# A sparse-attention stage with its batch set-up in another order

## Chip, cores and metric

The kernel runs on one core of a Trainium2 chip. The metric is the device time in microseconds of one execution, the median of several runs. Engines are named as in the profile: PE is the matmul engine (TensorE), DVE VectorE, ACT ScalarE, POOL GpSimd, SP the queue that issues DMAs.

## What is computed

The whole kernel is a two-layer decoder over x of shape 4 x 1024 x 256: attention, expert and feed-forward stages with layer norms between them. The change lies in one stage, a sparse attention with 16 heads of 16. Its reference, cut to what matters:

```python
q = _rope(x @ Wq, HD); k = _rope(x @ Wk, HD); v = x @ Wv
ck = einsum('bnkd,k->bnd', k in blocks of 16 + pe, wk_comp)   # 64 compressed keys
cv = einsum('bnkd,k->bnd', v in blocks of 16 + pe, wv_comp)
sc = einsum('bhsd,bhnd->bhsn', q4, ck4) * SCALE
a_comp = masked softmax of sc
imp = sc.mean(axis=(1, 2))          # importance of each block
top_idx = top_k(imp, 2)             # 2 blocks, the first 8 keys of each: 16 selected
a_sel = masked softmax of the scores against the selected keys
a_win = masked softmax of the scores within a window of 64
out = g[...,0:1]*out_comp + g[...,1:2]*out_sel + g[...,2:3]*out_win
return out @ Wo + bo
```

## The kernel before

Everything is one program of stages written by hand for each engine, in plain program order: an engine does its list from top to bottom, and semaphores (`wait_ge`, `then_inc`) order the engines among each other. The stage `sparse_attention` loops over b, the 4 batches of 1024 tokens. All its data are in on-chip memory; no DMA takes part in the loop. A batch has a set-up and a loop of slots.

The set-up. PE projects q and k in eight parts (L1443, w q and w k, banks of `S_` and `T_` in turn), ACT copies each raw part out (L1611), PE swaps pairs of rows of it by a product (L1451), and DVE makes the rotary embedding of it (L1758 to L1763, tiles `qT` and `kr`, which the profile calls nsa_kT). ACT copies x by halves between (L1614, L1616). Then PE computes v and the gate logits in eight token tiles (L1465), two banks in turn, so that the third waits until ACT has emptied the first (L1626, L1627). ACT writes `keo`, the keys multiplied by the parity of their head, in eight activations (L1622); POOL needs them for each slot's key tile. DVE sums q over all tokens (L1768), weights and sums the keys by blocks (L1771, L1774) and adds the position term (L1776), once for each half c of the features; `kw_prod` is its scratch tile. PE multiplies the sums of q with the compressed keys (L1472, the importance), then transposes all keys to token order (L1480), which ACT copies out (L1632). DVE takes the two largest (L1787, L1790), PE spreads their positions over the partitions (L1484), and DVE compares them with the token numbers into `picks` (L1798) and into the mask (L1801). With `picks` PE makes the compressed and selected values (L1489, with pe in L1490; 8 products of 256 columns) and the selected keys (L1494; 16 products of 16 columns). The trace shows each product of 32-bit numbers as two. ACT moves compressed values into both value tiles (L1637) and selected keys into `kcomp` (L1639), and scatters `kcomp` by parity into both key tiles (L1646, semaphore kc_split); DVE takes the selected values of its own heads (L1816).

The loop. A batch has 8 tiles of 128 tokens and 4 groups of heads, so 32 slots. A slot is software-pipelined: PE makes the scores of pair c (L1514, L1518), the transposes of c-1 (L1532, L1536), the weighting of c-2 (L1543 to L1552) and turns back c-3 (L1563); DVE finds the maxima (L1831) and subtracts (L1843); ACT takes exponentials (L1650) and copies. POOL copies q, keys, values and mask of a token tile (L1724 to L1731, semaphore tile_copied). The first slot's scores need the key tiles; the compressed and selected values are first read by the weighting in the third slot, and the bank `O_` is first written by L1563 in the fourth.

## Time and profile before

| | |
|---|---|
| median of 3 runs | 4777.89 us (4775.39 to 4782.72) |
| the profiled execution | 4782.34 us, span 4780.5 us |
| PE busy | 3847.8 us (80%) |
| DVE busy | 3213.6 us (67%) |
| ACT busy | 2027.6 us (42%) |
| POOL busy | 489.6 us (10%) |
| mean granted PE clock | 0.845 |

The stage of the change runs from about 2170 to 3065 us of the span; the busy shares above are means over all stages and say little of it. A batch begins every 225 us or so: about 56 us from one batch's last slot to the next batch's first, the rest slots. A granted clock of 1.00 is 2.4 GHz, 0.50 is 1.2 GHz.

In the timelines below a row tells the start, the time busy, the engine, the line and operation, what is written and read, and in brackets how long the engine had been idle before it and what released it. Instructions of one line that follow each other are merged into a row.

### The profile page before, as it was taken

How to read it: one execution, taken by the hardware profiler on the slowest of the kernel's cores; microseconds unless marked ns; L12 is line 12 of the kernel's file. 1: busy time of each engine (PE TensorE's matmuls, PEld its weight loads, DVE VectorE, ACT ScalarE, POOL GpSimd, SP SyncE). 2: the span in 40 equal slices, each digit the busy share in tenths (PEclk: the TensorE clock that was granted, in tenths of full speed). 3: DMA queues.
4: the chain of work that ended last, by engine and by line, in shares of the span. 5: the costliest groups of instructions: out<-in, count | busy, mean ns of one | idle time of the engine just before them, and what ended most of it. 6: DMA issues, size and time to landing. Idle time of an engine off the chain costs nothing. (4 is left out here: it accounts for less than half of the span.)

```text
span 4780.5 us, 64134 instructions
## 1 busy us (share of the span) xinstructions
PE 3847.8 (80%) x19294; PEld 2538.8 (53%) x19310; DVE 3213.6 (67%) x7451; ACT 2027.6 (42%) x4467; POOL 489.6 (10%) x631
## 2 busy tenths in 40 slices
PE   6566666666676647678989888899998999999999
PEld 3354444454454434344555555434444777777776
DVE  4999999999999983876767676634445333333333
ACT  5344444444444413874655555556553111111112
POOL 1111111111111111111000001101110000000000
PEclk7667666666667657998989999999999999999999
DMA  0000000000000002000000000000003000000001
GB/s 20 6 8 9 7 10 7 7 8 7 10 7 9 7 6 70 1 22 10 1 1 1 1 1 1 23 0 0 0 0 132 9 9 8 2 10 9 9 5 66
DMA packets 53046, 62.70 MB, mean 13 GB/s; under 512 B 6319, under 2 KB 34657, under 8 KB 52016
## 3 DMA queue, kind: packets, MB, share of 16 engines
q1 hardware_dynamic: 50672, 58.53, 3.6%
q0 software_dynamic: 1024, 0.28, 0.2%
q8 instruction: 110, 1.80, 0.2%
q14 instruction: 152, 1.25, 0.1%
q10 hardware_dynamic: 1088, 0.84, 0.1%
HBM read 42.83 MB, written 16.25 MB: 12 GB/s over the span
## 5 line engine op out<-in xcount | busy, mean ns | idle before, releaser
L2698 DVE TENSOR_TENSOR mesa_far_products<-mesa_far_products 128x128 f32<-128x128 f32 (+22 forms) x656 | 400.6, 611 | 3.3
L2690 DVE TENSOR_TENSOR mesa_far_products<-mesa_U 128x1760 f32<-128x1760 f32 (+3 forms) x224 | 402.1, 1795 | 0.0
L1831 DVE TENSOR_REDUCE nsa_top<-nsa_scores 128x4 f32<-128x256 f32 (+2 forms) x384 | 181.8, 529 | 151.3 <-PE nsa_scores L1518 133.7
L2139 PE MATMUL mesa_bank<-mesa_identity,mesa_k_beta 128*128 128x128 f32 x64 | 21.2, 434 | 282.0 <-ACT mesa_solution L2289 282.0
L2181 PE MATMUL mesa_bank<-mesa_v,mesa_weights 128*128 128x16 f32 x1024 | 184.6, 323 | 74.9 <-DVE mesa_weights L2627 57.0
L2181 PEld LDWEIGHTS mesa_bank<-mesa_v,mesa_weights 128*128 128x128 f32 x1024 | 182.4, 271 | 110.7 <-DVE mesa_weights L2627 84.4
L2130 PE MATMUL mesa_bank<-mesa_kk,all_x 128*128 128x136 f32 x1024 | 205.0, 360 | 41.6 <-issue 33.7
L2114 PE MATMUL mesa_bank<-mesa_log_f_upto,mesa_after 128*128 128x512 f32 x256 | 225.3, 978 | 6.1 <-ACT all_x L2341 5.2
L2341 ACT ACTIVATE all_x<-mesa_bank 128x512 f32<-128x512 f32 x128 | 76.0, 597 | 361.4 <-DVE mesa_weights L2627 333.4
L2130 PEld LDWEIGHTS mesa_bank<-mesa_kk,all_x 128*128 128x128 f32 x1024 | 185.8, 259 | 61.6 <-issue 59.2
L2198 PE MATMUL mesa_bank<-mesa_identity,mesa_o_normed 128*128 128x128 f32 x64 | 21.8, 444 | 227.2 <-POOL mesa_o_normed L2517 227.2
L509 ACT ACTIVATE ffn_hidden_b<-ffn_hidden_b,ffn_row_scales 128x256 f32<-128x256 f32 x128 | 65.0, 508 | 327.3 <-DVE ffn_hidden_b L567 327.3
L509 ACT ACTIVATE ffn_hidden_a<-ffn_hidden_a,ffn_row_scales 128x256 f32<-128x256 f32 x128 | 64.9, 507 | 323.1 <-DVE ffn_hidden_a L567 323.1
L1843 DVE TENSOR_TENSOR nsa_prob<-nsa_scores,nsa_top 128x384 f32<-128x384 f32 (+2 forms) x512 | 192.0, 434 | 4.4
L2351 ACT COPY mesa_A<-mesa_bank 128x272 f32<-128x272 f32 x256 | 162.3, 634 | 73.3 <-PE mesa_bank L2130 69.7
L770 PE MATMUL slot_bank<-slot_slots,slot_whhT 128*128 128x512 f32 x384 | 175.3, 592 | 0.0
L567 DVE TENSOR_TENSOR ffn_u<-ffn_u,ffn_bank 128x256 f32<-128x256 f32 x128 | 53.9, 421 | 164.8 <-PE ffn_bank L418 164.8
L2139 PEld LDWEIGHTS mesa_bank<-mesa_identity,mesa_k_beta 128*128 128x128 f32 x64 | 9.2, 202 | 288.6 <-issue 168.5
L1650 ACT ACTIVATE nsa_prob<-nsa_prob 128x1088 f32<-128x1088 f32 x128 | 142.2, 1111 | 40.8 <-DVE nsa_prob L1843 38.4
L2334 ACT ACTIVATE mesa_log_f_upto<-mesa_upto,mesa_log_f 128x128 f32<-128x128 f32 x512 | 153.1, 387 | 0.8
L1656 ACT COPY nsa_probT<-nsa_turned 128x512 f32<-128x512 f32 x256 | 138.3, 589 | 21.0 <-PE nsa_turned L1532 11.7
L1532 PE MATMUL nsa_turned<-nsa_identity,nsa_prob 128*128 128x128 f32 x1024 | 146.8, 289 | 0.0
(492 smaller groups left out, 9692.2 us busy)
## 6 DMA issues: line engine op xcount, KB each, us to landing
x_out<-all_x SPq DMA_DIRECT2D x16, 512.0 KB, 7.0
all_x<-x_out SPq DMA_DIRECT2D x15, 512.0 KB, 7.3
mesa_x_chunk<-in_x SPq DMA_DIRECT2D x32, 128.0 KB, 2.5
mesa_x_residual<-in_x SPq DMA_DIRECT2D x32, 128.0 KB, 2.5
x_out<-mesa_wo_out SPq DMA_DIRECT2D x32, 128.0 KB, 2.2
x_out<-ffn_x_tile SPq DMA_DIRECT2D x7, 512.0 KB, 3.1
ffn_h_w<-in_h1T SPq DMA_DIRECT2D x3, 1024.0 KB, 11.2
ffn_h_w<-in_h2T SPq DMA_DIRECT2D x3, 1024.0 KB, 15.9
```

Of the source, the lines that this page charges most:

```text
L770: mm = pe.matmul(bank[q][:], whhT[:, c, rows[g]], cur[:, c, x], start=c == 0, stop=stop and c == C - 1)
L1532: mm = pe_.transpose(T_[:, half, j * QT:(j + 1) * QT], prob[:, u, o:o + P], ident[:])
L1650: act.activation(prob[:, c % 2, :], prob[:, c % 2, :], ACT.Exp, scale=float(DH) ** -0.5).then_inc(s["exp_done"], 1)
L1831: dve.tensor_reduce(mx[:, u, r, :], S_[:, :, cols], AX.X, ALU.max).then_inc(s["max_done"], 1)
L1843: dve.tensor_tensor(dst[r][:, heads, :], S_[:, heads, cols], mx[:, u, r, heads].unsqueeze(2).to_broadcast([P, heads.stop - heads.start, co ...
L2114: pe.matmul(bk[d % 2][:], after[:], grouped(lfU[:], d), start=True, stop=False)
L2130: mm = pe.matmul(bk[2 + k % 2][:, e * TRI:(e + 1) * TRI], dec[:, u, q, d, j, :], kk[:, head(d, j), :], start=True, stop=True)
L2181: mm = pe.matmul(bk[7][:, h * DH:(h + 1) * DH], pm[:, d % 2, j * L:(j + 1) * L], vs[:, u, q, h * DH:(h + 1) * DH], start=d == 0 and j == 0 ...
L2334: act.activation(lfU[:, h, :], upto[:], ACT.Copy, scale=lf[:, u, q, h:h + 1]).then_inc(s["lfu_done"], 1)
L2351: act.copy(AY[:, u, 0:TRI, q * H + h0:q * H + h0 + 2].rearrange("p m e -> p e m"), src).then_inc(s["a_moved"], 1)
L2690: a = step(dve.tensor_tensor(far_p[:, 0:rows * size, :].rearrange("p (i j) s -> p i j s", i=rows), U[:, 0:rows, r:DH + 1, :], U[:, r, 0:ro ...
L2698: a = step(dve.tensor_tensor(far_p[:, 0:half * size, :], far_p[:, 0:half * size, :], far_p[:, (left - half) * size:left * size, :], ALU.add))
```

## The change

Four edits, all in the set-up of a batch:

1. On PE the selected keys (L1494 before) come ahead of the compressed and selected values (L1489, L1490), and these are written to the bank `O_` instead of `S_[:, 2]`. PE's waits for `vsel_done` and `vcs_moved` move from before the first slot into the third; a wait for `x_added` of the batch before is new, since `O_` is read there.
2. On ACT the eight copies by parity into `keo` move from behind the raw copies to behind the gate's exponential; the value copies (`vcs_moved`) move behind the key tiles (`kc_split`).
3. The sums of q over the tokens leave DVE. ACT makes them, with a copy whose accumulated output is the sum, behind the raw copies r = 5 and 6; the copy itself goes to DVE's scratch `kw_prod`.
4. DVE waits for those sums before it uses `kw_prod`, and reads the selected values from `O_`.

```diff
-                pe_.wait_ge(s["v_moved"], ONE + (b + 1) * 2 * NQ)
                 pe_.wait_ge(s["sel_done"], ONE + b * NQ + NQ)
-                for i in range(NQ):
-                    pe_.matmul(S_[:, 2, 0:D], picks[:, i, :], v[:, i + 1, :, 0:DH], start=i == 0, stop=False)
-                pe_.matmul(S_[:, 2, 0:D], pe_w[:], pe[:], start=False, stop=True).then_inc(s["cv_mm"], 1)
                 pe_.wait_ge(s["ktok_moved"], ONE + (b + 1) * NQ)
...
                 mm.then_inc(s["selk_mm"], 1)
+                pe_.wait_ge(s["v_moved"], ONE + (b + 1) * 2 * NQ)
+                pe_.wait_ge(s["x_added"], ONE + C * NQ * b)
+                for i in range(NQ):
+                    pe_.matmul(O_[:, 0:D], picks[:, i, :], v[:, i + 1, :, 0:DH], start=i == 0, stop=False)
+                pe_.matmul(O_[:, 0:D], pe_w[:], pe[:], start=False, stop=True).then_inc(s["cv_mm"], 1)
                 pe_.wait_ge(s["kc_split"], ONE + 8 * (b + 1))
-                pe_.wait_ge(s["vsel_done"], ONE + NG * (b + 1))
-                pe_.wait_ge(s["vcs_moved"], ONE + 2 * (b + 1))
...
+                    if p == 2:
+                        pe_.wait_ge(s["vsel_done"], ONE + NG * (b + 1))
+                        pe_.wait_ge(s["vcs_moved"], ONE + 2 * (b + 1))
...
+                    if r in (5, 6):
+                        act.wait_ge(s["roped"], ONE + b * 8 + 2 * (r - 4))
+                        act.wait_ge(s["qsum_done"], ONE + b * C + r - 5)
+                        act.activation(kw_prod[:], qT[:, r - 5, :], ACT.Copy, accum_out=qsum[:, r - 5:r - 4]).then_inc(s["qsum_done"], 1)
...
                 for c in range(C):
-                    dve.tensor_reduce(qsum[:, c:c + 1], qT[:, c, :], AX.X, ALU.add).then_inc(s["qsum_done"], 1)
-
+                    dve.wait_ge(s["qsum_done"], ONE + b * C + C)
```

The lines of the loops that ACT moves are unchanged but for `O_` in place of `S_[:, 2]`. Line numbers of the changed kernel differ by a few; the orders below have each kernel's own.

PE, from the position product to the first scores. Before:

```order
L1484 MATMUL nsa_scores<-nsa_top_start,nsa_ones 128x2
L1486 ISA
L1489 MATMUL nsa_scores<-nsa_v,nsa_comp_and_selected 128x256 x8
L1490 MATMUL nsa_scores<-nsa_pe,nsa_pe_w 128x256
L1491 ISA
L1494 MATMUL nsa_turned<-nsa_comp_and_selected,nsa_k_token 128x16 x16
L1498 ISA
L1501 ISA
L1507 ISA
L1511 ISA
L1514 MATMUL nsa_scores<-nsa_mask_tile,nsa_identity_b 128x272 x2
```

After:

```order
L1484 MATMUL nsa_scores<-nsa_top_start,nsa_ones 128x2
L1487 ISA
L1490 MATMUL nsa_turned<-nsa_comp_and_selected,nsa_k_token 128x16 x16
L1493 ISA
L1494 ISA
L1496 MATMUL nsa_out<-nsa_v,nsa_comp_and_selected 128x256 x8
L1497 MATMUL nsa_out<-nsa_pe,nsa_pe_w 128x256
L1500 ISA
L1506 ISA
L1510 ISA
L1513 MATMUL nsa_scores<-nsa_mask_tile,nsa_identity_b 128x272 x2
```

The sixteen products for the selected keys (nsa_k_token) now stand ahead of the eight for the values, and the values go to nsa_out.

ACT, from the last raw copies to the value tiles, and from the token keys to the key and value tiles. Before:

```order
L1607 REGISTER_ALU
L1611 COPY nsa_rope_raw<-nsa_turned 128x512
L1622 ACTIVATE nsa_k_even_odd<-nsa_kT,nsa_head_parity 128x512 x8
L1626 COPY nsa_v<-nsa_scores 128x16x16
L1627 COPY nsa_gate_logit<-nsa_scores 128x3
...
L1632 COPY nsa_k_token<-nsa_turned 128x256 x8
L1634 ACTIVATE nsa_gate_exp<-nsa_gate_logit 128x24
L1637 COPY nsa_v_comp_before_tile<-nsa_scores 64x16x16 x2
L1639 COPY nsa_k_comp<-nsa_turned 128x2x16
L1641 ISA
L1646 ACTIVATE nsa_k_tile<-nsa_k_comp,nsa_head_parity 128x2x64
L1646 ACTIVATE nsa_k_tile<-nsa_k_comp,nsa_head_parity 128x2x16
```

After:

```order
L1613 COPY nsa_rope_raw<-nsa_scores 128x512
L1619 REGISTER_ALU
L1620 ACTIVATE nsa_k_weighted,nsa_q_sum<-nsa_qT 128x1024
L1609 REGISTER_ALU
L1613 COPY nsa_rope_raw<-nsa_turned 128x512
L1625 COPY nsa_v<-nsa_scores 128x16x16
...
L1631 COPY nsa_k_token<-nsa_turned 128x256 x8
L1633 ACTIVATE nsa_gate_exp<-nsa_gate_logit 128x24
L1639 ACTIVATE nsa_k_even_odd<-nsa_kT,nsa_head_parity 128x512 x8
L1642 COPY nsa_k_comp<-nsa_turned 128x2x16
...
L1649 ACTIVATE nsa_k_tile<-nsa_k_comp,nsa_head_parity 128x2x16
L1652 COPY nsa_v_comp_before_tile<-nsa_out 64x16x16 x2
```

The eight copies by parity (nsa_k_even_odd) stand behind the gate's exponential, the sums of q between raw copies, and the copies of compressed values behind the key tiles.

DVE, behind the last part of the rotary embedding. Before:

```order
L1763 TENSOR_TENSOR nsa_kT<-nsa_rope_cos,nsa_rope_sin 128x512
L1765 REGISTER_ALU
L1768 TENSOR_REDUCE nsa_q_sum<-nsa_qT 128x1
L1770 ISA
L1771 TENSOR_TENSOR nsa_k_weighted<-nsa_kT,nsa_wk_comp 128x1024
L1773 REGISTER_ALU
L1774 TENSOR_REDUCE nsa_k_comp<-nsa_k_weighted 128x64
L1776 TENSOR_SCALAR nsa_k_comp<-nsa_k_comp,nsa_pe_sum 128x64
L1768 TENSOR_REDUCE nsa_q_sum<-nsa_qT 128x1
```

After:

```order
L1769 TENSOR_TENSOR nsa_kT<-nsa_rope_cos,nsa_rope_sin 128x512
L1771 REGISTER_ALU
L1774 ISA
L1775 REGISTER_ALU
L1776 TENSOR_TENSOR nsa_k_weighted<-nsa_kT,nsa_wk_comp 128x1024
L1778 REGISTER_ALU
L1779 TENSOR_REDUCE nsa_k_comp<-nsa_k_weighted 128x64
L1781 TENSOR_SCALAR nsa_k_comp<-nsa_k_comp,nsa_pe_sum 128x64
L1776 TENSOR_TENSOR nsa_k_weighted<-nsa_kT,nsa_wk_comp 128x1024
```

Two reductions over 1024 elements (nsa_q_sum) are gone from the row.

## Rows read from the trace of the kernel before

**Rows 1.** timeline: start us, busy us, engine, line; DVE, steady slots, first batch

```profile
2235.03 1.42 DVE L1831 TENSOR_REDUCE nsa_top<-nsa_scores 128x4 f32<-128x256 f32 x3 [2.66 <-PE nsa_scores L1518]
...
2239.56 1.42 DVE L1831 TENSOR_REDUCE nsa_top<-nsa_scores 128x4 f32<-128x256 f32 x3 [1.38 <-PE nsa_scores L1518]
```

**Rows 2.** the same columns; PE, set-up of the second batch and its first scores

```profile
2416.27 7.20 PE L1465 MATMUL nsa_scores<-nsa_wv_and_wg,nsa_x_row 128*128 128x259 f32 x24 [2.43 <-ACT nsa_gate_logit L1627]
2423.40 0.38 PE L1472 MATMUL nsa_scores<-nsa_k_comp,nsa_q_sum 128*1 128x64 f32 x4
...
2429.27 3.69 PE L1489 MATMUL nsa_scores<-nsa_v,nsa_comp_and_selected 128*128 128x256 f32 x16 [1.83 <-DVE nsa_comp_and_selected L1798]
2432.90 0.69 PE L1490 MATMUL nsa_scores<-nsa_pe,nsa_pe_w 16*128 16x256 f32 x2
2433.52 3.74 PE L1494 MATMUL nsa_turned<-nsa_comp_and_selected,nsa_k_token 128*128 128x16 f32 x32
2440.42 1.09 PE L1514 MATMUL nsa_scores<-nsa_mask_tile,nsa_identity_b 128*128 128x272 bf16 x4 [3.16 <-ACT nsa_k_tile L1646]
2441.44 1.29 PE L1518 MATMUL nsa_scores<-nsa_k_tile,nsa_q_tile 32*128 32x272 f32 x8
```

**Rows 3.** the same columns; DVE, second batch

```profile
2414.72 1.22 DVE L1768 TENSOR_REDUCE nsa_q_sum<-nsa_qT 128x1 f32<-128x1024 f32 x1 [0.19 <-DVE nsa_kT L1763]
...
2422.16 0.25 DVE L1776 TENSOR_SCALAR nsa_k_comp<-nsa_k_comp,nsa_pe_sum 128x64 f32<-128x64 f32 x1
...
2443.37 1.42 DVE L1831 TENSOR_REDUCE nsa_top<-nsa_scores 128x4 f32<-128x256 f32 x3 [8.43 <-PE nsa_scores L1518]
```

**Rows 4.** the same columns; ACT, second batch

```profile
2407.75 0.59 ACT L1611 COPY nsa_rope_raw<-nsa_scores 128x512 f32<-128x512 f32 x1 [1.99 <-PE nsa_scores L1443]
...
2410.80 5.09 ACT L1622 ACTIVATE nsa_k_even_odd<-nsa_kT,nsa_head_parity 128x512 f32<-128x512 f32 x8
...
2427.44 0.23 ACT L1634 ACTIVATE nsa_gate_exp<-nsa_gate_logit 128x24 f32<-128x24 f32 x1
...
2437.61 2.12 ACT L1646 ACTIVATE nsa_k_tile<-nsa_k_comp,nsa_head_parity 128x128 f32<-128x128 f32 x8
```

**Rows 5.** one line (L825): duration ns least/median/most, first and last start

```profile
L825 ACT ACTIVATE slot_attn<-slot_score,slot_minus_top x12: 1133/1136/1148, 3135.9 to 3549.3; 77x1024 f32<-77x1024 f32 x12
L825 ACT ACTIVATION_READ_ACCUMULATOR slot_attn<-slot_score,slot_minus_top x12: 183/188/188, 3137.0 to 3550.3; 77x1 f32 x12
```

**Rows 6.** timeline, POOL, second batch: its first tile

```profile
2431.54 0.40 POOL L1724 COPY nsa_q_tile<-nsa_qT 128x256 f32 x1 [82.61 <-DVE nsa_gate L1808]
...
2433.68 0.42 POOL L1731 COPY nsa_v_comp_before_tile<-nsa_v 64x272 f32 x1 [0.24 <-POOL nsa_mask_tile L1727]
```

**Rows 7.** timeline, PE, set-up of the third batch

```profile
2641.22 5.52 PE L1465 MATMUL nsa_scores<-nsa_wv_and_wg,nsa_x_row 128*128 128x259 f32 x24 [2.43 <-ACT nsa_gate_logit L1627]
2647.51 0.38 PE L1472 MATMUL nsa_scores<-nsa_k_comp,nsa_q_sum 128*1 128x64 f32 x4 [0.77 <-DVE nsa_k_comp L1776]
...
2653.38 5.29 PE L1489 MATMUL nsa_scores<-nsa_v,nsa_comp_and_selected 128*128 128x256 f32 x16 [1.83 <-DVE nsa_comp_and_selected L1798]
```

**Rows 8.** windows: us busy (PE, PEld, DVE, ACT, POOL), granted clock, DMA

```profile
2654.60:2656.60 2.00, 2.00 (x6) 1.53 (x6) 0.45 (x4) 0.00 (x0) 0.95 (x2) 0.50 0.00 0
2438.30:2440.30 2.00, 0.00 (x0) 0.00 (x0) 0.00 (x0) 1.44 (x6) 0.00 (x0) 0.50 0.00 0
303.40:305.20 1.80, 1.76 (x9) 1.76 (x9) 1.80 (x3) 1.77 (x4) 0.00 (x0) 0.50 0.01 5
```

**Rows 9.** timeline, PE: short matmuls at the low and at the full clock

```profile
303.44 1.89 PE L2181 MATMUL mesa_bank<-mesa_v,mesa_weights 128*128 128x16 f32 x8 [5.25 <-DVE mesa_weights L2627]
...
1001.92 1.07 PE L2181 MATMUL mesa_bank<-mesa_v,mesa_weights 128*128 128x16 f32 x8 [0.16 <-DVE mesa_weights L2627]
```

**Rows 10.** timeline, PE, second batch: scores after the clock has risen

```profile
2458.27 0.81 PE L1514 MATMUL nsa_scores<-nsa_mask_tile,nsa_identity_b 128*128 128x272 bf16 x4
2459.01 0.74 PE L1518 MATMUL nsa_scores<-nsa_k_tile,nsa_q_tile 32*128 32x272 f32 x8
```

More of the change, by code:

```diff
@@ L1614, in _ @@
                         act.copy(xb[:, 0, :], xf[:, 0, bass.ts(b, S)]).then_inc(s["x_copied"], 1)
+                    if r in (5, 6):
+                        act.wait_ge(s["roped"], ONE + b * 8 + 2 * (r - 4))
+                        act.wait_ge(s["qsum_done"], ONE + b * C + r - 5)
+                        act.activation(kw_prod[:], qT[:, r - 5, :], ACT.Copy, accum_out=qsum[:, r - 5:r - 4]).then_inc(s["qsum_done"], 1)
                     if r == 3:
                         act.copy(xb[:, 1, :], xf[:, 1, bass.ts(b, S)]).then_inc(s["x_copied"], 1)
-                for r in range(4):
-                    m, t = r // 2, r % 2
-                    x = slice(t * W, (t + 1) * W)
-                    act.wait_ge(s["roped"], ONE + b * 8 + 5 + r)
-                    for par in range(2):
-                        act.activation(keo[:, m, par, PAD + t * W:PAD + (t + 1) * W], kr[:, m, x], ACT.Copy,
-                                       scale=parity[:, par:par + 1]).then_inc(s["k_split"], 1)
                 for i in range(NQ):
@@ L1634, in _ @@
                 act.activation(ge[:], gl[:], ACT.Exp).then_inc(s["g_exp"], 1)
-                act.wait_ge(s["cv_mm"], ONE + b + 1)
-                for u in range(2):
-                    act.copy(vcp_t[0:NB, u, :, 0, 0:DH], S_[0:NB, 2, 0:D].rearrange("p (h d) -> p h d", h=H)).then_inc(s["vcs_moved"], 1)
+                for r in range(4):
+                    m, t = r // 2, r % 2
+                    x = slice(t * W, (t + 1) * W)
+                    act.wait_ge(s["roped"], ONE + b * 8 + 5 + r)
+                    for par in range(2):
+                        act.activation(keo[:, m, par, PAD + t * W:PAD + (t + 1) * W], kr[:, m, x], ACT.Copy,
+                                       scale=parity[:, par:par + 1]).then_inc(s["k_split"], 1)
                 act.wait_ge(s["selk_mm"], ONE + b + 1)
@@ L1646, in _ @@
                             act.activation(dst[:, :, at], kcomp[:, :, part], ACT.Copy, scale=parity[:, par:par + 1]).then_inc(s["kc_split"], 1)
+                act.wait_ge(s["cv_mm"], ONE + b + 1)
+                for u in range(2):
+                    act.copy(vcp_t[0:NB, u, :, 0, 0:DH], O_[0:NB, 0:D].rearrange("p (h d) -> p h d", h=H)).then_inc(s["vcs_moved"], 1)
                 act.sem_inc(s["carrier"], 1)
@@ L1814, in _ @@
                     c, _, par = head(g, 0)
-                    src = S_[NB:P, 2, c * P:(c + 1) * P].rearrange("p (h e d) -> p h e d", h=G, e=2)[:, :, par, :]
+                    src = O_[NB:P, c * P:(c + 1) * P].rearrange("p (h e d) -> p h e d", h=G, e=2)[:, :, par, :]
                     dve.tensor_tensor(vsel[:, g, :, 0:DH], src, own_sel.unsqueeze(2).to_broadcast([G * SEL, G, DH]), ALU.mult) \
```

## The prediction

> **What bounds the kernel now.** The change touches one stage, the sparse attention of the four batches, some 880 of 4780 us. I read that stage from its loop inwards. In the steady loop each tile-and-group slot takes 4.53 us, and DVE waits 1.38 us in it for PE's scores [rows 1], so PE is the bound there and nothing in the change makes a slot shorter. Between the loops stands the set-up of a batch, done once for each of 4 batches, a chain in which one engine waits for the next. Its times are told from the end of the rotary embedding on DVE, at 2414.53 in the second batch (what the first reduction waited for, [rows 3]). Three waits of PE end late there [rows 2]. First 2.43 us ahead of the third value tile: ACT first does eight copies by parity, 5.09 us from 2410.80 [rows 4], before it empties the first value tile's bank. Then 1.83 us for the selection. Last 3.16 us ahead of the first scores: PE has done the selected keys (L1494), and ACT now needs the small copy and 2.12 us of L1646 before scores can run, while the compressed values (L1489), which only the third slot uses, were done earlier. The first scores start at 2440.42 and DVE's first maximum at 2443.37 [rows 2, 3].
>
> **Query sums on ScalarE.** DVE loses two reductions over 1024 elements, 1.22 us each by the row, about 1.15 each from start to start: 2.3 us [rows 3]. ACT gains two passes with an accumulator. The nearest row is 1.136 us and a read of 0.188, 1.32 together [rows 5]; ACT waits 1.99 us for PE ahead of the raw copy that follows [rows 4], so 0.6 us of cover is left and I count nothing; if the pass were 0.7 us longer than that, each would cost its excess on the rope chain, twice. The compressed keys are then ready at 2422.41 - 2.3 = 2420.1.
>
> **Parity copies late.** ACT empties the value banks at once, so the 2.43 us wait of PE goes and the eight value tiles end by about 2419.4 (first two end at 2413.84, the other six take 5.52 us at full clock in the third batch [rows 7]). The importance product (L1472) needs both: it stands at 2423.40 [rows 2] and will stand at 2420.25, 3.15 us earlier, with DVE the later of the two. In the third batch it already waits 0.77 us for DVE [rows 7], and only the 2.3 us of DVE count. Two batches were like the second, two like the third: 2 x 3.15 + 2 x 2.3 = **10.9 us**. Behind the product everything keeps its distances: transposes, position, 1.83 us of wait, selection. The copies now start after the gate's exponential, which ends at 2427.67 [rows 4] and will end at 2424.5, and run 5.09 us to 2429.6. Two things queue behind them. ACT's copy of the selected keys is wanted when L1494 is done, from 2426.1 + 3.74 = 2429.9: 0.3 us of slack. POOL's first tile took 2.56 us from 2431.54 to 2434.10 [rows 6] and will start at about 2430, ready by 2432.6. Both are hidden as long as L1489 and L1490 run on PE, so I count zero; were that cover gone, the copies would cost the few tenths by which they overrun.
>
> **Selected keys in front.** PE does L1494, then L1489 and L1490 (4.25 us from 2429.27 to 2433.52 [rows 2]). ACT's 2.4 us of key tiles now lie beside that, and PE's 3.16 us wait shrinks to about 0.1: 4 x 3.06 = **12.2 us**. The value copies and DVE's selected values, each under 0.7 us in the timeline, move behind L1490, beside the first scores; they end some 1.5 us after it, and DVE's first maximum stands at least 2.1 after it (1.55 of scores and 0.6 to be released), so they cost nothing. The wait for them on PE stands now in the third slot, after both are long done. Writing to the output bank adds a wait for the batch before, also long done.
>
> **TensorE's clock, the large unknown.** The clock fell to 0.50 behind L1494 in the second batch, though PE had been busy with it [rows 2, 8]: these short products do not hold it up. In the third batch it fell in the wait for the selection, was 0.50 in L1489 [rows 8], and L1489 took 5.29 instead of 3.69 us [rows 2, 7]; the fourth was alike. So 2 x 1.6 = **3.2 us** of slow L1489 are in the time before and count as removed here, since I charge a new cost instead. In the new order a wait of 1.83 us is followed by L1494, two idle-like stretches in a row, and I take it that the clock falls in them in every batch. L1494 was never seen at the low clock. The nearest rows are L2181's, the same 128x16 shape: eight take 1.89 us at the low and 1.07 at the full clock [rows 8, 9], 1.77 times. By that L1494 costs between nothing and 2.9 us more; I take 1.9, since the wait ahead of it and its own weak activity together let the fall come early in it rather than late: **-7.6 us**. L1489 and L1490 then start at the low clock; their extra lies between the 1.6 just seen and 4.0 (all of it at half speed). I take 2.2: **-8.8 us**. In return the clock is back when the first scores come: 2.39 us become 1.55 [rows 2, 10], 4 x 0.84 = **3.3 us**. Then PE waits for the first maxima as before and I expect the clock to fall and return as before, with the same first three slots.
>
> The page "TensorE: Matmul & The Clock Gate" of the Trainium skill, section "LDWEIGHTS (loading the stationary operand)", gives a weight load as its columns divided by 1.2, whatever the clock. By it L1494, bound by its loads, would not slow down and the sum would be 7.6 us better; L2181's two rows speak against it here, with 1.89 against 1.07.
>
> **Sum.** 10.9 + 12.2 + 3.2 - 7.6 - 8.8 + 3.3 = 13.2 us off. The profiled execution took 4782.3 us, 1.8 more than its span of 4780.5, and would take 4769.1; it stands 4.4 above the median of 4777.9, so the median should go to **4765**. Both unknowns at their good end give 10.9 + 12.2 + 3.2 + 3.3 = 29.6 off (4748); both at their bad end, 11.6 and 16 us, with slow scores, give 26.3 - 27.6 = -1.3, 4779.
>
> **Rivals.** *The clock stays up:* L1494 follows close enough on busy stretches. For it speaks that in the second batch the same wait of 1.83 us alone did not lower it; against it the fall behind L1494. 4748, chance 0.10. *The clock falls, but L1494 keeps its pace:* 13.2 + 7.6 = 20.8 off, 4757, chance 0.08. *The clock returns a slot late in the loop:* the first slots are half waits, and the return hangs on how they lie in time, which the change shifts. A slot at the low clock costs 4.53 x 2.39/1.55 = 7.0 us, 2.5 more; once in each batch that is 10 us, 3 off are left, 4775, chance 0.17. *A new wait on ACT* (parity copies longer than 5.09 us beside DVE, or accumulating passes that hold up the raw copies) gives 1 to 2 us a batch back: 4771, chance 0.05. *Slower:* the same late return, but by two slots more in every batch, and L1489 wholly slow: 13.2 - 20 - 7.2 = -14, 4792. It decides from 3.3 us a batch lost beyond the forecast, between one and two slots; against it speaks that the scores at 2458.27, 15 us after the first maximum, ran at the full clock [rows 3, 10], and the other batches were alike. Chance 0.06.
>
> **How the numbers follow.** The forecast has 0.54, its own range 4759 to 4771. About 0.2%, 9.6 us, is what a measurement here can tell from no change. Faster by more: 0.45 of the forecast's 0.54, 0.18 of the two better cases, 0.01 of the new wait, 0.64. The late return, most of the new wait and the forecast's rest lie within: 0.30. Slower: 0.06. The range 4749 to 4778 takes in all but the full gain and the slow case.
>
> **What would show it.** Right: no wait between the second and third value tile; importance product 5.8 us after the last rope sum; parity copies done before L1494's successor on ACT; no ACT wait ahead of the first scores; granted clock 0.50 in the end of L1494 and in the beginning of L1489, with L1494 at 4 to 7 us and L1489 at 5 to 7; first maximum 25 to 27 us after the last rope sum instead of 28.8; the gaps between the first maxima as before. Wrong: L1494 still 3.7 us, slot gaps of 7 us after the third, raw copies later than PE's projections.

## The result

| | before | changed |
|---|---|---|
| median of 8 runs each | 4778.52 us (4774.17 to 4784.18) | 4762.03 us (4757.82 to 4764.19) |
| the profiled execution | 4782.34 us, span 4780.5 | 4762.14 us, span 4760.3 |
| PE busy | 3847.8 us | 3886.3 us |
| DVE busy | 3213.6 us | 3202.3 us |
| ACT busy | 2027.6 us | 2035.4 us |
| mean granted PE clock | 0.845 | 0.844 |

The medians lie 16.5 us apart. The estimated ratio of the times is 0.996 (95% interval 0.9951 to 0.9969), which is 15 to 23 us less. The forecast was 4765 us, 13 us less. The two profiled executions lie 20.2 us apart, since that of before is high among its runs. Terms are compared in this pair below.

PE is busy 38.5 us longer, but this is not the change. Here are both kernels ahead of the stage (columns as in [rows 8]), the one before first:

```profile
0.00:2170.00 2170.00, 1392.85 (x6357) 975.86 (x6374) 1940.32 (x4576) 996.02 (x2566) 324.21 (x396) 0.70 0.04 12
0.00:2170.00 2170.00, 1434.84 (x6358) 1001.64 (x6375) 1939.13 (x4576) 995.95 (x2567) 300.79 (x396) 0.69 0.04 12
```

In these stages, which no edit touches, PE is busy 42 us longer at a slightly lower clock, and the first batch reaches its last rope sum at 2189.32 instead of 2189.78, so this costs nothing. In the stage itself (2170 to 3065 us before, to 3045 in the changed kernel) PE is busy 790.65 us instead of 794.71. There some matmuls take longer and others less, as follows. The timeline of PE in the changed kernel, second batch, from the value tiles to the first scores (columns as in [rows 2], to which it answers):

```profile
2408.22 7.16 PE L1465 MATMUL nsa_scores<-nsa_wv_and_wg,nsa_x_row 128*128 128x259 f32 x32
2416.80 0.38 PE L1472 MATMUL nsa_scores<-nsa_k_comp,nsa_q_sum 128*1 128x64 f32 x4 [1.41 <-DVE nsa_k_comp L1781]
...
2422.66 5.18 PE L1490 MATMUL nsa_turned<-nsa_comp_and_selected,nsa_k_token 128*128 128x16 f32 x32 [1.82 <-DVE nsa_comp_and_selected L1803]
2427.67 5.59 PE L1496 MATMUL nsa_out<-nsa_v,nsa_comp_and_selected 128*128 128x256 f32 x16
2433.19 0.69 PE L1497 MATMUL nsa_out<-nsa_pe,nsa_pe_w 16*128 16x256 f32 x2
2433.82 0.64 PE L1513 MATMUL nsa_scores<-nsa_mask_tile,nsa_identity_b 128*128 128x272 bf16 x4
2434.39 0.74 PE L1517 MATMUL nsa_scores<-nsa_k_tile,nsa_q_tile 32*128 32x272 f32 x8
```

The wait of 2.43 us between value tiles is gone (one row of 32 records now), and so is the wait of 3.16 us ahead of the first scores. A wait for DVE of 1.41 us stands ahead of the importance product, where PE had none in this batch. The selected keys (now L1490) take 5.18 us instead of 3.74, the values (now L1496) 5.59 instead of 3.69. The scores run at the full clock.

ACT's timeline in the same batch answers to [rows 4] and [rows 5]:

```profile
2401.95 1.06 ACT L1620 ACTIVATE nsa_k_weighted<-nsa_qT 128x1024 f32<-128x1024 f32 x1
2402.91 0.19 ACT L1620 ACTIVATION_READ_ACCUMULATOR nsa_k_weighted<-nsa_qT 128x1 f32 x1
2404.04 0.58 ACT L1613 COPY nsa_rope_raw<-nsa_scores 128x512 f32<-128x512 f32 x1 [0.94 <-PE nsa_scores L1443]
...
2420.95 4.99 ACT L1639 ACTIVATE nsa_k_even_odd<-nsa_kT,nsa_head_parity 128x512 f32<-128x512 f32 x8
...
2427.87 0.18 ACT L1642 COPY nsa_k_comp<-nsa_turned 128x32 f32<-128x32 f32 x1 [1.92 <-PE nsa_turned L1490]
2428.18 2.12 ACT L1649 ACTIVATE nsa_k_tile<-nsa_k_comp,nsa_head_parity 128x128 f32<-128x128 f32 x8
```

The sum of q took 1.06 and 0.19 us, and the raw copy behind it still waited 0.94 us for PE: a free place for it. The parity copies ended 1.92 us before ACT could take the selected keys, and the key tiles (L1649) were ready 3.6 us before PE had finished the values and the product with pe behind them (L1497).

On DVE, same batch, the answer to [rows 3]:

```profile
2411.20 1.22 DVE L1776 TENSOR_TENSOR nsa_k_weighted<-nsa_kT,nsa_wk_comp 128x1024 f32<-128x1024 f32 x1 [0.38 <-DVE nsa_kT L1769]
...
2435.77 1.42 DVE L1836 TENSOR_REDUCE nsa_top<-nsa_scores 128x4 f32<-128x256 f32 x3 [0.53 <-issue]
...
2441.08 1.42 DVE L1836 TENSOR_REDUCE nsa_top<-nsa_scores 128x4 f32<-128x256 f32 x3 [2.17 <-PE nsa_scores L1517]
...
2445.61 1.42 DVE L1836 TENSOR_REDUCE nsa_top<-nsa_scores 128x4 f32<-128x256 f32 x3 [1.39 <-PE nsa_scores L1517]
```

The last rope sum ends at 2410.82 (0.38 before the first of these rows), so the first maximum comes 24.95 us behind it, where it came 28.85 behind it before (2443.37 less 2414.52). The next two maxima follow after 5.31 and 4.53 us, the latter being the steady slot of [rows 1].

The clock in windows of PE, second batch of the changed kernel (us busy of PE, PEld, DVE, ACT, POOL, then the granted clock), beside [rows 8]:

```profile
2422.70:2424.70 2.00, 2.00 (x19) 2.00 (x19) 1.60 (x12) 2.00 (x5) 0.00 (x0) 1.00 0.03 8
2424.70:2426.70 2.00, 2.00 (x12) 2.00 (x11) 0.00 (x0) 1.25 (x3) 0.00 (x0) 0.50 0.00 0
...
2430.70:2432.70 2.00, 2.00 (x9) 1.67 (x9) 0.00 (x0) 0.00 (x0) 1.34 (x4) 0.80 0.00 0
2432.70:2434.70 2.00, 2.00 (x13) 1.07 (x15) 0.11 (x1) 0.63 (x2) 0.00 (x0) 1.00 0.00 0
...
2438.70:2440.70 2.00, 2.00 (x12) 0.65 (x10) 0.21 (x1) 1.11 (x1) 0.00 (x0) 0.50 0.00 0
...
2442.70:2444.70 2.00, 0.82 (x8) 0.31 (x8) 1.49 (x5) 0.98 (x3) 0.00 (x0) 1.00 0.00 0
```

The selected keys begin at 2.4 GHz, 19 matmuls in 2 us, and 2 us later the clock is at 1.2 GHz and the same products come 12 in 2 us. It stays there into the values and is back for their end and for the scores. It falls again in the wait for the first maxima and is back by 2442.70.

The four batches side by side, in us after each batch's last rope sum on DVE; durations are those of all records of a line:

| | before: batches 1, 2, 3, 4 | changed |
|---|---|---|
| importance product starts | 8.87, 8.88, 8.03, 8.04 | 5.96 to 5.98 |
| values, duration | 3.69, 3.69, 5.29, 5.28 | 5.26, 5.59, 5.50, 5.49 |
| selected keys, duration | 3.75 in all | 5.50, 5.18, 5.26, 5.28 |
| first scores start | 25.90, 25.90, 26.65, 26.65 | 22.98 to 23.00 |
| first maximum | 28.82, 28.85, 29.59, 29.61 | 24.90, 24.95, 24.95, 24.96 |
| first to last maximum | 150.97, 151.15, 151.00, 150.98 | 151.39, 148.85, 148.86, 151.46 |

The first maxima come 3.92 + 3.90 + 4.64 + 4.65 = 17.1 us earlier, and the slots between the first and the last take 3.5 us less in sum. That makes 20.6 and is the difference of the pair (20.2).

### The profile page after: what moved, and what is told of

It is laid out like the page before. It is cut to its first block and busy times, and to the rows that moved or that the text cites. A ratio compares the mean times of both kernels' runs of the same rounds, so it can differ in the third digit from the quotient of the medians.

```text
span 4760.3 us, 64158 instructions
## 1 busy us (share of the span) xinstructions
PE 3886.3 (82%) x19294; PEld 2565.9 (54%) x19310; DVE 3202.3 (67%) x7443; ACT 2035.4 (43%) x4483; POOL 466.2 (10%) x631
## 3 DMA queue, kind: packets, MB, share of 16 engines
q0 software_dynamic: 1024, 0.28, 0.2%
## 5 line engine op out<-in xcount | busy, mean ns | idle before, releaser
L2135 PE MATMUL mesa_bank<-mesa_kk,all_x 128*128 128x136 f32 x1024 | 214.9, 373 | 41.9 <-issue 34.0
```

Of the source, the lines that this page charges most:

```text
L2135: mm = pe.matmul(bk[2 + k % 2][:, e * TRI:(e + 1) * TRI], dec[:, u, q, d, j, :], kk[:, head(d, j), :], start=True, stop=True)
```

## Experiments: one edit at a time

The forecast is a sum of terms. If the terms add, each edit alone gives its own. A rival holds that they share waits and the clock, so that one alone gives something else. A full 2 x 2 x 2 table tells the two apart. "Late" is the copies by parity of edit 2, "sums" is edits 3 and 4, and "order" is edit 1 together with ACT's value copies behind the key tiles. All times are medians against the kernel before on the same chip.

**Late copies alone.** The kernel before, with this edit:

```diff
@@ ACT, behind the raw copies @@
-                for r in range(4):
-                    m, t = r // 2, r % 2
-                    x = slice(t * W, (t + 1) * W)
-                    act.wait_ge(s["roped"], ONE + b * 8 + 5 + r)
-                    for par in range(2):
-                        act.activation(keo[:, m, par, PAD + t * W:PAD + (t + 1) * W], kr[:, m, x], ACT.Copy,
-                                       scale=parity[:, par:par + 1]).then_inc(s["k_split"], 1)
@@ ACT, behind the gate's exponential @@
+                for r in range(4):
...
+                                       scale=parity[:, par:par + 1]).then_inc(s["k_split"], 1)
```

> Only the copies by parity move behind the gate's exponential; PE's order and DVE's sums of q are as before. Theory (the two edits of the set-up work only together): the wait of 2.43 us between the second and third value tile goes, but the importance product then waits for DVE. It comes 8.0 us after the last rope sum in all batches instead of 8.9, 8.9, 8.0, 8.0, and the values are taken at the low clock in all four (5.3 us) instead of in two: 2 x 0.85 - 2 x 1.6 = -1.5, so 0 to 3 us slower than before. Rival (the copies alone were the bound): 2.43 us a batch, 10 us faster.

Measured: 4793.99 us against 4781.86, ratio 1.0024 (1.0015 to 1.0034), **12 us slower**. A miss. PE's timeline of this kernel, second batch:

```profile
2426.73 0.59 PE L1472 MATMUL nsa_scores<-nsa_k_comp,nsa_q_sum 128*1 128x64 f32 x4 [3.48 <-DVE nsa_k_comp L1776]
2427.24 4.57 PE L1480 MATMUL nsa_turned<-nsa_identity,nsa_kT 128*128 128x128 f32 x16
...
2434.16 6.22 PE L1489 MATMUL nsa_scores<-nsa_v,nsa_comp_and_selected 128*128 128x256 f32 x16 [1.83 <-DVE nsa_comp_and_selected L1798]
2440.93 5.44 PE L1494 MATMUL nsa_turned<-nsa_comp_and_selected,nsa_k_token 128*128 128x16 f32 x32
```

The value tiles end early, as they should, but PE then waits 3.48 us in one piece for DVE. Before, it waited 2.43 us earlier on, and in the third and fourth batch 0.77 us for DVE as well. Two windows of this wait and what follows (columns as above):

```profile
2424.00:2426.00 2.00, 0.00 (x0) 0.00 (x0) 1.97 (x2) 0.00 (x0) 0.00 (x0) 0.91 0.00 0
2426.00:2428.00 2.00, 1.27 (x8) 1.04 (x8) 1.21 (x6) 0.23 (x2) 0.00 (x0) 0.50 0.00 0
```

The clock falls in the wait, and transposes, values and keys are all slow in this batch and in the fourth. In the first and third it falls 1.1 to 1.4 us behind the wait, in the transposes, and the keys are back at 3.75 us. The importance product came up to 0.8 us earlier (8.04 instead of 8.87), and the first maximum 2.5, 4.9, 1.7 and 4.2 us later, 13.3 in sum. The slots behind it give 3.6 us back.

**Sums on ACT alone.** The kernel before, with:

```diff
@@ ACT, in the loop of the raw copies @@
+                    if r in (5, 6):
+                        act.wait_ge(s["roped"], ONE + b * 8 + 2 * (r - 4))
+                        act.wait_ge(s["qsum_done"], ONE + b * C + r - 5)
+                        act.activation(kw_prod[:], qT[:, r - 5, :], ACT.Copy, accum_out=qsum[:, r - 5:r - 4]).then_inc(s["qsum_done"], 1)
@@ DVE @@
-                    dve.tensor_reduce(qsum[:, c:c + 1], qT[:, c, :], AX.X, ALU.add).then_inc(s["qsum_done"], 1)
+                    dve.wait_ge(s["qsum_done"], ONE + b * C + C)
```

> Only the sums of q move from DVE to ACT; the copies by parity stay early and PE's order is as before. Theory: DVE is ready 2.1 us earlier, but the value tiles, held up by the copies, end 7.4 to 8.9 us after the last rope sum, so the importance product gains 0 in the batches where the value tiles run at the low clock and 0.6 us in the others: 0 to 3 us faster. Rival (DVE's sums were the bound by themselves): 2.1 us a batch, 8 us faster. If the accumulating pass holds up the raw copies, the rope takes longer than 2.575 us a part.

Measured: 4784.66 against 4781.86, 1.0005 (0.9996 to 1.0014), no change. The importance product starts at 7.19 in three batches (8.87 in the other): now the value tiles set it, which still wait for the parity copies. In those three the clock falls just behind the next wait, 0.4 to 0.7 us into the values. Here is the first batch, with a window of the wait and one of the values:

```profile
2202.01 5.38 PE L1489 MATMUL nsa_scores<-nsa_v,nsa_comp_and_selected 128*128 128x256 f32 x16 [1.84 <-DVE nsa_comp_and_selected L1801]
```

```profile
2200.20:2202.00 1.80, 0.00 (x0) 0.02 (x1) 1.75 (x11) 0.20 (x2) 0.00 (x0) 1.00 0.00 0
2202.50:2204.50 2.00, 2.00 (x6) 1.56 (x5) 1.15 (x9) 0.00 (x0) 0.20 (x1) 0.50 0.03 8
```

So 1.7 us earlier on one side are 1.7 us of slow values on the other, and the first maximum stands at 28.82 to 28.87, where it was in the first two batches of before. Against the third and fourth it gains 0.75 us each, too little to be told from noise.

**Both of these**, the two diffs above together, PE's order as before.

> Both edits of e1 and e2, PE's order as before (values, then selected keys). Theory: importance product at 6.0 us after the last rope sum in all batches (2.9, 2.9, 2.1, 2.1 us earlier), values at the low clock in all four batches (1.6 us more in two of them): 10 - 3.2 = 7 us faster, against 0 to 3 for each edit alone. The 3.16 us wait for ACT ahead of the first scores is still there. Rival: sum of the two single edits, about 0.

Measured: 4769.73 against 4781.86, 0.9974 (0.9963 to 0.9985), **12 us faster**, where 7 were expected. The expectation had the values at the low clock in all four batches. That was wrong. PE, second batch:

```profile
2418.67 0.38 PE L1472 MATMUL nsa_scores<-nsa_k_comp,nsa_q_sum 128*1 128x64 f32 x4 [1.42 <-DVE nsa_k_comp L1779]
...
2424.54 3.69 PE L1489 MATMUL nsa_scores<-nsa_v,nsa_comp_and_selected 128*128 128x256 f32 x16 [1.83 <-DVE nsa_comp_and_selected L1801]
...
2435.72 1.08 PE L1514 MATMUL nsa_scores<-nsa_mask_tile,nsa_identity_b 128*128 128x272 bf16 x4 [3.19 <-ACT nsa_k_tile L1650]
```

Together they leave one wait of 1.42 us, and the values are at 3.69 us in all four batches. The importance product is 9.9 us earlier in sum over the batches and the 3.2 us of slow L1489 in two of them are gone, which makes 13.1; the first maxima are 13.0 us earlier in sum. The wait for ACT ahead of the scores (3.19) is untouched. The waits of 1.42 and 1.83 us did not lower the clock here: it was 1.00 through the values and the keys, and fell 0.5 us into the wait behind the keys. The changed kernel differs from this one in the order alone, and there the clock falls 1.7 to 2.0 us into the keys.

**Order alone**, and **order with each of the others.** From the changed kernel, the sums put back on DVE, the copies by parity put back behind the raw copies, or both:

```diff
@@ sums back on DVE: order alone, order and late @@
-                    if r in (5, 6):
...
-                        act.activation(kw_prod[:], qT[:, r - 5, :], ACT.Copy, accum_out=qsum[:, r - 5:r - 4]).then_inc(s["qsum_done"], 1)
...
-                    dve.wait_ge(s["qsum_done"], ONE + b * C + C)
+                    dve.tensor_reduce(qsum[:, c:c + 1], qT[:, c, :], AX.X, ALU.add).then_inc(s["qsum_done"], 1)
...
@@ keo back behind the raw copies: order alone, order and sums @@
+                for r in range(4):
...
+                                       scale=parity[:, par:par + 1]).then_inc(s["k_split"], 1)
@@ and taken out behind the gate's exponential @@
...
```

> Only PE's order changes (selected keys ahead of the values, values in the output bank, value copies of ACT behind the key tiles); the copies by parity stay early and DVE sums q. Theory: from the end of the selection to DVE's first maximum the changed kernel took 13.1 us, the kernel before 14.1 in two batches and 15.7 in two; importance at 8.9 or 8.0 us as before. So 2 x 1.0 + 2 x 2.6 = 7 us faster, plus or minus 3 by how the clock returns in the first slots; selected keys 5.2 to 5.5 us instead of 3.75 and values 5.3 to 5.6 instead of 3.69. Rival (the low clock of these lines comes from the shorter set-up, not from the order): selected keys at 3.75 us and 12 to 15 us faster.

> The changed kernel with the sums of q back on DVE: PE's new order and the late copies by parity. Theory: importance product at 8.0 us after the last rope sum (DVE is the bound, as in e1), the selection at 13.9; PE has worked little before, so the clock falls in the wait for the selection or early in the selected keys, as in the two such batches of e4: keys 7.0, values 5.3, first maximum at 28.5. Against 28.8, 28.8, 29.6, 29.6 before: 0 to 4 us faster than before, 16 slower than the changed kernel with all three edits. Rival (the edits add up: e1's 12 us slower and e4's 0): 12 us slower than before.

> The changed kernel with the copies by parity back in front of the value copies: PE's new order and the sums of q on ACT. Theory: importance product at 7.2 or 8.9 us as in e2, selection at 13.1 or 14.7, first maximum 13.1 to 14.6 later by how early the clock falls: 27.7 us after the last rope sum, 1 to 2 us a batch less than before, 3 to 8 us faster than before. Rival (sum of e2 and e4): the same time as before.

Order alone measured 4782.37 against 4781.86, 0.9999 (0.999 to 1.0008): nothing, where 7 us were expected. Its PE, second batch:

```profile
2425.90 7.00 PE L1490 MATMUL nsa_turned<-nsa_comp_and_selected,nsa_k_token 128*128 128x16 f32 x32 [1.82 <-DVE nsa_comp_and_selected L1800]
...
2432.74 5.25 PE L1496 MATMUL nsa_out<-nsa_v,nsa_comp_and_selected 128*128 128x256 f32 x16
```

The keys took 5.65, 7.00, 7.00 and 6.22 us. With 7.00 against 3.75 they give back the 3.16 us that the order takes off ACT's wait, and the values give back more. The first maxima come 2.5 us earlier in sum, not 7. The profiled execution, 4775.13, is the fastest of its eleven, so its rows tell where time went and not how much. Order and late: 4781.9 against 4781.98, 0.9997 (0.9988 to 1.0006), with the 3.48 us wait for DVE and 7.00 us of keys in every batch. The time came as expected, but not by the expected path: the first maxima stand at 30.9 to 31.0 us instead of 28.5, and the loop, with only one slow slot in every batch, gives 8.4 us back. Order and sums: 4769.24 against 4781.98, 0.9971 (0.9959 to 0.9983), 13 us faster, twice what was expected; the first maxima stand at 27.8 (5.6 us earlier in sum), and all four batches have the slow slot only once (5.3, then 4.53), which gives the rest.

| us against before | PE order as before | selected keys in front |
|---|---|---|
| neither | 0 | 0 |
| late copies | +12 | 0 |
| sums on ACT | +3, within the noise | -13 |
| both | -12 | -16 (as timed beside the changed kernel) |

The rival holds: the edits do not add. No edit alone made the kernel faster, and one made it slower. Sums with either of the others give most of the gain. What the remaining edit adds to such a pair is not clear of the noise: the intervals of the two pairs (0.9974, 0.9971) and of the changed kernel (0.996) overlap.

## Experiments: is it the clock?

The forecast charges 16 us to the clock. If the short products behind a wait let it fall, then wider products, or work in the wait, must give most of these 16 us back. If the 5.2 us of the keys were something else, a port or a bank, they must not.

**Wide keys.** The changed kernel, the product of the selected keys over all 128 columns of `picks` instead of 16; ACT reads the 16:

```diff
-                        mm = pe_.matmul(T_[:, 2, c * SEL:(c + 1) * SEL], ktok[:, i, c * P:(c + 1) * P], picks[:, i, NB:NB + SEL],
+                        mm = pe_.matmul(T_[:, 2, c * P:(c + 1) * P], ktok[:, i, c * P:(c + 1) * P], picks[:, i, :],
...
```

> The changed kernel, with the sixteen products for the selected keys taken over all 128 columns of the selection tile instead of 16 (ACT copies the 16 that count out of it). Each is paced by its weight load, so at the full clock the group should still take 3.75 us, but it keeps PE's columns moving. Theory (these short products let the clock fall, and that costs the 1.5 us in them and the 1.8 us in the values behind): selected keys 3.7 to 5.3 us, values 3.7 to 4.0, so 1.8 to 3.3 us a batch, 7 to 13 us faster than the changed kernel, 4749 to 4755. Rival (the slower lines come from something else, such as the parity copies or POOL beside them): selected keys 5.2 to 5.5 and values 5.3 to 5.6 as in the changed kernel, same time, or slower if 128 columns cost more than the load.

**Filled wait.** The changed kernel, with two products of 512 columns that nobody uses ahead of the wait for the selection:

```diff
+                pe_.wait_ge(s["v_moved"], ONE + (b + 1) * 2 * NQ)
+                for _ in range(2):
+                    pe_.matmul(S_[:, 3, :], w["wq"][:, 0, 0:P], kr[:, 0, 0:W], start=True, stop=True)
```

> The changed kernel with two products of 512 columns (1.72 us at the full clock, result unused) in PE's 1.83 us wait for the selection; the selected keys keep their 16 columns. Theory: the wait no longer helps the clock down, but the short products do, so the fall comes later, in or behind them: selected keys 3.75 to 4.5 us, values still slower than 3.69 in most batches; 1 to 2 us a batch, 3 to 8 us faster than the changed kernel. Rival (only the wait lowers the clock): keys 3.75, values 3.69, 3.3 us a batch, 13 us faster.

**Both**, the two diffs together.

> Both e5 and e6: nothing between the transposes and the first scores leaves PE without work. Theory: full clock up to the first scores in all four batches, selected keys 3.75, values 3.69, first maximum 21.6 us after the last rope sum instead of 24.9: 13 us faster than the changed kernel, 4749, plus or minus 3 by how the clock returns in the first slots. Rival as in e5: no gain.

Measured, against 4782.64: 4752.74, 0.9942 (0.9928 to 0.9955), with wide keys; 4753.42, 0.9942 (0.9928 to 0.9955), with the filled wait; 4755.0, 0.9939 (0.9925 to 0.9952), with both. The changed kernel was not timed beside them. By the ratios (0.996 for it) each is 9 to 10 us better, by the medians, each less its own before, 11 to 13, and all three are alike within their intervals. For the filled wait 3 to 8 were expected, for both 13. PE with wide keys, second batch, and its windows:

```profile
2418.40 3.83 PE L1490 MATMUL nsa_turned<-nsa_comp_and_selected,nsa_k_token 128*128 128x128 f32 x32 [1.83 <-DVE nsa_comp_and_selected L1803]
2422.07 3.62 PE L1496 MATMUL nsa_out<-nsa_v,nsa_comp_and_selected 128*128 128x256 f32 x16
...
2430.93 1.10 PE L1513 MATMUL nsa_scores<-nsa_mask_tile,nsa_identity_b 128*128 128x272 bf16 x4 [3.38 <-DVE nsa_prob L1848]
```

```profile
2418.40:2420.40 2.00, 2.00 (x18) 2.00 (x18) 1.65 (x13) 2.00 (x5) 0.00 (x0) 1.00 0.04 8
2420.40:2422.40 2.00, 2.00 (x19) 1.97 (x18) 0.00 (x0) 1.42 (x4) 0.00 (x0) 1.00 0.00 0
2422.40:2424.40 2.00, 2.00 (x11) 1.77 (x10) 0.00 (x0) 1.88 (x8) 1.89 (x4) 1.00 0.00 0
```

The wait ahead of them is the same 1.83 us, but the clock stays at 1.00 through keys and values, and eight times the columns take 3.83 us where 16 took 3.74 at the full clock. The weight loads, busy for 2.00 and 1.97 of 2.00 us in the windows, set the pace. That shows the cause of the slow keys and values in the changed kernel: the low clock, and the short products behind the wait as what lets it fall. The filled wait shows the other half of it, PE in the first batch and a window of its values:

```profile
2201.45 1.98 PE L1488 MATMUL nsa_scores<-nsa_kT,nsa_wq 128*128 128x512 f32 x4
2203.35 3.74 PE L1493 MATMUL nsa_turned<-nsa_comp_and_selected,nsa_k_token 128*128 128x16 f32 x32
2206.94 5.39 PE L1499 MATMUL nsa_out<-nsa_v,nsa_comp_and_selected 128*128 128x256 f32 x16
```

```profile
2207.60:2209.60 2.00, 2.00 (x7) 1.56 (x6) 0.00 (x0) 1.96 (x8) 1.76 (x5) 0.50 0.00 0
```

Without an idle moment ahead of them the keys stay at 3.74, yet behind them the values are slow (5.39) in two batches of four. So the fall can follow the 16-column products with no wait between. In the second batch of before it did not come so early: the clock was still 1.00 when the keys ended, and fell some 0.9 us into PE's wait for ACT, ahead of the window in [rows 8].

With wide keys the first maxima stand at 21.61 to 21.66 instead of 24.95, 3.3 us a batch or 13 in sum, and 13.3 is what the low clock costs keys and values in the changed kernel (table further below). The profiled executions lie only 9.4 us apart, since the loop took some back: the gaps are now 5.31, 5.31 and 6.2 to 6.3 in every batch, where two batches of the changed kernel had one slow gap only, and that is 2.6 us in each of them. The filled wait shows the same trade within one execution: the two batches with slow values reach their first maximum 1.7 us later, but have one slow slot only and need 2.5 us less from there to the last.

**Filled first slots.** With wide keys and the filled wait, and three unused products of 512 columns behind the first scores, one behind the first transposes:

```diff
+                    for _ in range(3 if p == 0 else 0):
+                        pe_.matmul(T_[:, 0, :], w["wq"][:, 0, 0:P], kr[:, 0, 0:W], start=True, stop=True)
...
+                    if p == 1:
+                        pe_.wait_ge(s["vsel_done"], ONE + NG * (b + 1))
+                        pe_.wait_ge(s["vcs_moved"], ONE + 2 * (b + 1))
+                        for _ in range(1):
+                            pe_.matmul(O_[:, :], w["wq"][:, 0, 0:P], kr[:, 0, 0:W], start=True, stop=True)
```

> e7, and unused products of 512 columns also in PE's waits of the first two slots (three behind the first scores, one behind the first transposes; the wait for the selected values moves a slot forward for that). Theory: the clock stays up from the set-up into the loop, and the gaps between the first maxima are 4.53 us at once instead of 5.3, 5.3, 5.8 to 6.3: 2.3 to 3.8 us a batch more, 9 to 15 us faster than e7, 4735 to 4740. Rival (the first gaps are long because the pipeline fills): gaps of 5.3 stay, or get longer since the fillers stand in the way; same as e7 or slower.

Measured: 4741.91, 0.9916 (0.9902 to 0.9929), 13 us better than without by the medians and 11 by the ratios. DVE, second batch:

```profile
2426.17 1.42 DVE L1846 TENSOR_REDUCE nsa_top<-nsa_scores 128x4 f32<-128x256 f32 x3 [0.52 <-issue]
...
2430.70 1.42 DVE L1846 TENSOR_REDUCE nsa_top<-nsa_scores 128x4 f32<-128x256 f32 x3 [1.39 <-PE nsa_scores L1520]
...
2435.24 1.42 DVE L1846 TENSOR_REDUCE nsa_top<-nsa_scores 128x4 f32<-128x256 f32 x3 [1.39 <-PE nsa_scores L1520]
```

Every gap is 4.53 us from the first slot on. The long first slots were no filling of the pipeline but PE at the low clock. Before, where they were 5.3, 5.3 and 5.8 to 6.0, the clock was at 0.50 in them too, but no run fills them there.

**Filled batch change.** The same, with four more unused products ahead of the last turn of the output (`p > LAST + 3`) and three behind the loop:

```diff
+                        for _ in range(4 if p > LAST + 3 else 0):
+                            pe_.matmul(T_[:, 0, :], w["wq"][:, 0, 0:P], kr[:, 0, 0:W], start=True, stop=True)
...
+                for _ in range(3):
+                    pe_.matmul(T_[:, 0, :], w["wq"][:, 0, 0:P], kr[:, 0, 0:W], start=True, stop=True)
```

> e8, and unused products of 512 columns also between batches: four in PE's 4.0 us wait for the last tile's attention, three in the 1.7 to 2.2 us before the next batch's projections. Theory: the first eight projection records run at the full clock, 3.8 us instead of 6.6 to 7, three times: 6 to 9 us faster than e8, 4733 to 4736. Rival (the wait before the projections is PE's own, for code or registers, and the fillers only lengthen the queue): 0 to 3 us slower than e8.

Measured: 4734.84 (4 runs, 4732.55 to 4741.97) against 4781.98, 0.9901 (0.9886 to 0.9916), 7 us better again. PE at the change of batch, without and with these products (the first two rows are of the kernel with filled first slots only):

```profile
2378.10 3.78 PE L1443 MATMUL nsa_scores<-all_x,nsa_wq 128*128 x4 [1.65 <-issue]
2381.67 3.18 PE L1443 MATMUL nsa_turned<-all_x,nsa_wq 128*128 x4
```

```profile
2374.18 2.74 PE L1614 MATMUL nsa_turned<-nsa_kT,nsa_wq 128*128 128x512 f32 x6
2377.12 1.98 PE L1443 MATMUL nsa_scores<-all_x,nsa_wq 128*128 x4 [0.19 <-issue]
2378.93 2.06 PE L1443 MATMUL nsa_turned<-all_x,nsa_wq 128*128 x4
```

The first two projections of a batch take 1.98 and 2.06 us instead of 3.78 and 3.18. This is the fastest kernel of the study, 47 us under the kernel before and some 28 under the changed one (0.9901 against 0.9960). In its profile the third batch's selected keys began 2.4 us later than in the others. The clock fell there in the transposes ahead, behind the wait of 1.41 us, and the unused products ran at 1.2 GHz, 3.78 us instead of 1.98, and held up the keys, whose selection had been ready 1.8 us before:

```profile
2624.35 3.78 PE L1488 MATMUL nsa_scores<-nsa_kT,nsa_wq 128*128 128x512 f32 x4
```

So filling a wait has a price when the clock falls all the same. Why it fell in this batch alone stays open.

## Why the prediction was right, and where its terms were off

The sign, the likeliest case and the size held: 4762.03 lies in the forecast's own range of 4759 to 4771. Term by term, in the profiled pair:

| term | forecast | measured |
|---|---|---|
| importance product earlier | 10.9 | 9.9 (2.91, 2.90, 2.06, 2.07) |
| ACT's wait ahead of the scores | 12.2 | 12.6 (3.16 a batch to none) |
| slow values of before | 3.2 | 3.2 |
| selected keys at the low clock | -7.6 | -6.2 (1.75, 1.44, 1.52, 1.54) |
| values at the low clock | -8.8 | -7.1 (1.57, 1.90, 1.81, 1.80) |
| first scores to first maximum | 3.3 | 4.0 (2.92 to 2.96 become 1.92 to 1.97) |
| first slots | 0 | 3.5 |
| sum | 13.2 | 19.9 |

The pair differs by 20.2 us and the medians by 16.5, so 3.7 us of what the pair shows beyond the forecast do not stand in the medians. Of the 6.7 us between the two sums 3.5 are the first slots and 3.1 the keys and values, charged too dear; the other terms nearly cancel.

- **Query sums.** Right in place; 0.2 us a batch were missed: DVE's first block product starts 0.38 us behind the rope sum instead of 0.19, behind the added wait for the sums. The accumulating pass costs nothing on the rope chain, 0.94 us of cover are left, where 0.6 were forecast.
- **Parity copies.** Right for the whole change: 4.99 us, done in time, POOL's first tile from 2426.75 on. But the term was told as one that the late copies earn by removing the 2.43 us wait. Alone they lose 12 us, since the wait only moves and grows to 3.48 us, and the clock goes with it. The forecast used the sums' 2.3 us in the same term and so hid that it needs both.
- **Selected keys in front.** Right: no wait for ACT is left. Alone it is worth nothing.
- **The clock.** Right where it falls, in every batch within the selected keys. Both sizes lie within the ranges given, but for 1.57 in the first batch, and each sum is a fifth too dear. The fall comes about 2 us into the keys, and the rise before the values end. That the sizes came so close is in part luck. The ranges were wide, and with the sums on ACT and the copies early the same order had its keys at 5.12 to 6.63 us and its values at 5.66 to 6.03. One reading was too strong: that the clock fell in the second batch of before though PE had been busy. The window in [rows 8] begins 1.0 us after PE had stopped, and the clock was 1.00 until some 0.1 us before it. Keys wholly at the low clock took 7.00 against 3.75 us for the same 32 records, with the loads as pace. The Trainium skill's "TensorE: Matmul & The Clock Gate", section "LDWEIGHTS (loading the stationary operand)", gives one formula for a load, its columns divided by 1.2 in ns, 107 for these 128. The trace is near it at the full clock, with 117 ns a record, but not at the low one, with 219, and the measurement decides.
- **The first slots.** This step failed: "I expect the clock to fall and return as before, with the same first three slots". The clock came back two slots sooner in batches 2 and 3 (5.31, 4.53, 4.53), which is worth 2.3 and 2.1 us, and later in none by more than about 0.5. The rival I gave 0.17 had the return hang on how the slots lie in time, but put it later: its sign was wrong. The first maximum at 24.95 also lies just outside the 25 to 27 given.

What stays open is why the clock returns after one slow slot in some batches and after three in others. It turned out differently for the four batches of one execution. That it hangs on how PE's stretches lie in time is my reading, and no run isolates it.

## To carry over

A wait of PE can cost twice, once for itself and once for the matmuls behind it that then run at 1.2 GHz. Not every wait does: with late copies and sums alone the waits of 1.42 and 1.83 us left the clock up, and in the changed kernel it fell in the narrow products behind the same two. So an edit that removes a wait must be read with the waits that it merges or leaves. Here the same late copies were worth +12, -15, 0 or -3 us, by which of the other two edits were there. Many products of few columns stood badly behind a wait. Where their weight loads set the pace they could be widened to 128 columns at 0.1 us for 32 records. Where a wait can't be removed, products that nobody reads may fill it, though at the low clock they can hold up what stands behind them. Widening and filling together gave some 28 us here beyond the change, more than the change itself.

## Unexpected of the hardware

Products of 128x128 weights with 16 and with 128 columns took the same, 3.74 and 3.83 us for 32 records at the full clock; but with 16 columns behind the wait the granted clock fell during them in all four batches, and with 128 it stayed at 1.00 through them and the values in all four. A row that shows PE busy for all of 2 us (2422.70 to 2424.70 in the changed kernel) was no sign that the clock would hold. And 16-column products do slow down with the clock, 7.00 us for 32 at 1.2 GHz.
